# A decoder layer on one core: third normalisation and router by halves, counts in PSUM, shared expert by chunk

### What does this kernel compute?

```python
x = x + attention(layernorm(x))            # 16 heads, decayed scores
x = x + cross_attention(layernorm(x), ctx) # 64 context rows, 16 heads
xf = layernorm(x).reshape(2048, 256)
shared = silu(xf @ Sg) * (xf @ Su) @ Sd    # hidden size 256
probs = softmax(xf @ Wr)                   # 16 experts
topk_p, topk_i = top_k(probs, 2)
for each expert e:                         # hidden size 128
    routed += silu(xf @ Wg[e]) * (xf @ Wu[e]) @ Wd[e] * weight_of(e)
out = x + routed + shared
```

### What does the change do?

The third normalisation's statistics and roots are taken by half inside the cross pipeline. POOL normalises halves 0 to 5, DVE halves 6 and 7. PE transposes the halves and runs the router by half, the first ones ahead of the last `cross_values` and `cross_project`; ACT copies each transposed half once, and the router reads that copy. DVE makes the choices in two parts of eight tiles. `picked` becomes bf16, and the counts before each tile are summed in PSUM by matmuls that write all later tiles' columns, in place of sixteen adds on DVE. The two gate-up groups of the first chunk stand between the router and the counts. The shared expert goes chunk by chunk with both halves of its channels, summed in PSUM, so that there are four adds into the residual in place of eight. The scatters go by choice, then by tile. The exponentials of the router weights move behind the tile loop.

```diff
+            # POOL, behind the loop of the second normalisation
+            for h in range(NH - 2):
+                pool.wait_ge(s_ln3, 1 if h < 3 else 2)
+                for i in range(HT * h, HT * (h + 1)):
+                    nm = nc.gpsimd.tensor_scalar(xe[:, i, :], resid[:, i, :], mv[:, i, 0:1], rstd[:, i:i + 1],
+                                                 ALU.subtract, ALU.mult)
+                nm.then_inc(s_n3, 1)
-            pool.wait_ge(s_place, 1)
-            for t in range(TILES):
-                for r in range(TOPK):
+            for r in range(TOPK):
+                pool.wait_ge(s_place, r + 1)
+                for t in range(TILES):
                     nc.gpsimd.indirect_dma_start(x_slots, ...)
...
+            def router(h):
+                g = h // (NH // 2)
+                pe.wait_ge(s_fT, h + 1)
+                after(pe, s_res2, NH * g)
+                for i in range(HT * h, HT * (h + 1)):
+                    for k in range(KD):
+                        mm = nc.tensor.matmul(ps[:, 6 - 2 * g, ...], fT[:, k, i * P:(i + 1) * P], wr_sb[:, k, :], ...)
+                mm.then_inc(s_lg_ps, 1)
+            def counts(g):
+                pe.wait_ge(s_picked, g + 1)
...
+                for t in range(TILES // 2 * g, TILES // 2 * (g + 1)):
+                    later = slice(0 if t == 0 else t, TILES + 1)
+                    nc.tensor.matmul(ct[:, later, :], ones_bf[:],
+                                     picked[:, t:t + 1, :].to_broadcast([P, TILES + 1 - t, E_ROUTED]),
+                                     start=(t == 0), stop=False)
+                if g == 1:
+                    nc.tensor.matmul(ct[:, 0:TILES, :], not_before[:], picked, start=False, stop=True).then_inc(s_count_ps, 1)
...
+            def down(c):
+                pe.wait_ge(s_hid, KD * (c + 1))
...
+                for t in range(CT):
+                    for m in range(KD):
+                        mm = nc.tensor.matmul(ps[:, 4 + t // 2, (t % 2) * D:(t % 2 + 1) * D],
+                                              hid[c % 2][:, m, t * P:(t + 1) * P], wcur[:, m, 4 * F:],
+                                              start=(m == 0), stop=(m == KD - 1))
...
-            for h in range(-2, NH + 2):
+            for h in range(-2, NH + 1):
...
+            expert_in(0)
+            expert_in(1)
+            cross_values(NH - 1)
+            for h in range(2, 6):
+                expert_in(h)
+            router(0)
+            cross_project(NH - 1)
+            expert_in(6)
+            for h in range(1, 5):
+                router(h)
+            expert_in(7)
+            for h in range(5, NH):
+                router(h)
+            gate_up(0, 0)
+            gate_up(1, 0)
+            counts(0)
+            counts(1)
+            gate_up(0, 1)
+            gate_up(1, 1)
+            down(0)
...
+            down(2)
+            down(3)
             destinations()
-            shared_half(1)
...
             # ACT, in the cross loop
+                if h == 5:
+                    for k in range(3):
+                        half_root3(k)
+                if h == 7:
+                    bring_in(ACT.Sqrt, 3)
+                    for k in range(3, 6):
+                        half_root3(k)
...
             # DVE, cross_stats of a half
                     tile_stats(i, i)
+                nc.vector.drain()
+                for i in range(HT * h, HT * (h + 1)):
+                    nc.vector.bn_aggr(mv[:, i, :], stats[:, i, :])
+                nc.vector.drain()
+                nc.vector.tensor_scalar(std[:, HT * h:HT * (h + 1)], mv[:, HT * h:HT * (h + 1), 1], EPS, None, ALU.add)\
+                    .then_inc(s_var3, 1)
...
             # DVE, in and behind the cross loop
+                if h == 4:
+                    rstd3(0, 3)
+                    tables()
+                if h == 5:
+                    rstd3(3, 6)
+            rstd3(7, 8)
+            normed3(7, 4)
+            choices(0)
+            choices(1)
+            hidden(0, 0)
-            for t in range(TILES):
-                nc.vector.drain()
-                nc.vector.tensor_tensor(before[:, t + 1, :], before[:, t, :],
-                                        ps[:, 5, TE + t * E_ROUTED:TE + (t + 1) * E_ROUTED], ALU.add)
...
+            hidden(0, 1)
...
+            hidden(1, 0)
+            hidden(1, 1)
+            accumulate(0)
+            some_hot(0)
...
```

More of the change, by code:

```diff
@@ L213, in decoder_layer @@
         over = table(4 * TE, E_ROUTED, E_ROUTED)
-        before = table(5 * TE, TILES + 1, E_ROUTED)
         ended = table(6 * TE + E_ROUTED, SLOT_TILES, E_ROUTED)
@@ L550, in _ @@
         def _(pe):
-            for s in (s_xnT_ps, s_q_ps, s_kv_ps, s_lat_ps, s_k_ps, s_v_ps, s_sc, s_pT_ps, s_o_ps, s_gu):
+            for s in (s_xnT_ps, s_q_ps, s_kv_ps, s_lat_ps, s_k_ps, s_v_ps, s_sc, s_pT_ps, s_o_ps):
                 pe.sem_inc(s, 1)
-            pe.sem_inc(s_y, RING)
             def transposes(src, first=0):
@@ L854, in _, with expert_in @@
             pe.wait_ge(s_sel, 3)
-            for h in range(-2, NH + 2):
+            T3_BANK = (6, 7, 0, 1, 2, 3, 0, 5)
+            def expert_in(h):
+                if h < NH - 2:
+                    pe.wait_ge(s_n3, h + 1)
+                else:
+                    pe.wait_ge(s_n3v, h + 1 - (NH - 2))
+                if h == 1:
+                    pe.wait_ge(s_xq, NH)
+                if h == 2:
+                    pe.wait_ge(s_xp, NH)
+                if h == 6:
+                    pe.wait_ge(s_fT, 3)
+                if h == 7:
+                    pe.wait_ge(s_xoT, NH)
+                for k in range(KD):
+                    for t in range(HT):
+                        mm = nc.tensor.transpose(ps[:, T3_BANK[h], k * HW + t * P:k * HW + (t + 1) * P],
+                                                 xe[:, HT * h + t, k * P:(k + 1) * P], ident[:])
+                mm.then_inc(s_T3, 1)
@@ new lines, in router @@
+            def router(h):
[3 more added lines that the diff above has]
+                for i in range(HT * h, HT * (h + 1)):
+                    for k in range(KD):
+                        mm = nc.tensor.matmul(ps[:, 6 - 2 * g, i % (TILES // 2) * E_ROUTED:(i % (TILES // 2) + 1) * E_ROUTED],
+                                              fT[:, k, i * P:(i + 1) * P], wr_sb[:, k, :], start=(k == 0), stop=(k == KD - 1))
+                mm.then_inc(s_lg_ps, 1)
@@ new lines, in counts @@
+            def counts(g):
+                pe.wait_ge(s_tri, 2)
+                pe.wait_ge(s_picked, g + 1)
+                if g == 0:
+                    pe.wait_ge(s_fT, 2)
+                ct = ps[:, 7, 0:(TILES + 1) * E_ROUTED].rearrange("p (t e) -> p t e", e=E_ROUTED)
+                for t in range(TILES // 2 * g, TILES // 2 * (g + 1)):
[5 more added lines that the diff above has]
+                    nc.tensor.matmul(ct[:, 0:TILES, :], not_before[:], picked, start=False, stop=True).then_inc(s_count_ps, 1)
@@ new lines, in gate_up @@
+            def gate_up(m, c):
+                pe.wait_ge(s_wcur[m], 48)
+                pe.wait_ge(s_fT, HT * (c + 1))
+                after(pe, s_hid, KD * (c - 1) + m + 1)
+                if c == 0:
+                    pe.wait_ge(s_fT, 7)
+                for a in range(2):
+                    for k in range(KD):
+                        mm = nc.tensor.matmul(ps[:, 2 * m + a, :], wcur[:, m, (2 * a + k) * F:(2 * a + k + 1) * F],
+                                              fT[:, k, c * CHUNK:(c + 1) * CHUNK], start=(k == 0), stop=(k == KD - 1))
+                mm.then_inc(s_gu, 1)
@@ new lines, in down @@
+            def down(c):
+                pe.wait_ge(s_hid, KD * (c + 1))
+                if c == 0:
+                    pe.wait_ge(s_fT, NH)
+                    pe.wait_ge(s_lg, 2)
+                after(pe, s_acc, c)
+                for t in range(CT):
[3 more added lines that the diff above has]
+                                              start=(m == 0), stop=(m == KD - 1))
+                mm.then_inc(s_y, 1)
@@ L873, in _ @@
                     cross_project(h - 2)
[L876 to L879, removed]
             expert_in(0)
[L882 to L892, removed]
@@ L895, in counts @@
[L895 to L914, removed]
@@ new lines, in _ @@
+            router(0)
[13 more added lines that the diff above has]
+            down(0)
+            gate_up(0, 2)
+            gate_up(1, 2)
+            down(1)
+            gate_up(0, 3)
@@ L1007, in _ @@
             pe.wait_ge(s_wres, 48 * E_ROUTED)
-            pe.wait_ge(s_acc, RING + 2 * NCHUNK)
+            pe.wait_ge(s_acc, NCHUNK)
+            pe.wait_ge(s_dest, 1)
             for j in range(3):
@@ L1020, in _ @@
         def _(act):
-            for s in (s_std, s_xnT, s_q, s_kv, s_lat, s_k, s_v, s_prob, s_pT, s_silu):
+            for s in (s_std, s_xnT, s_q, s_kv, s_lat, s_k, s_v, s_prob, s_pT):
                 act.sem_inc(s, 1)
@@ L1174, in cross_exp, with half_root3, expert_in @@
```

(202 more changed lines are left out.)

65 lines of the change are left out of this document (25 added, 40 removed).

### What does the profiler show before the change?

The page is one execution under the profiler, slowest core; times in us unless marked ns, Lnnn a source line. Parts: engine busy times, 40 slices in busy tenths (PEclk is TensorE's granted clock), DMA queues, the critical chain, the costliest instruction groups (busy, mean ns, idle before and its releaser), DMA issues.

```text
span 764.6 us, 14609 instructions
## 1 busy us (share of the span) xinstructions
PE 599.8 (78%) x4741; PEld 339.1 (44%) x4742; DVE 353.8 (46%) x1001; ACT 408.5 (53%) x530; POOL 260.1 (34%) x271
## 2 busy tenths in 40 slices
PE   0799815999999999999986899866464298899950
PEld 0444402334444444444445677646432146666630
DVE  1507992333443343333332678764464243444435
ACT  2134325999999999999992556423200002333316
POOL 3015633971980694000003332100057300444440
PEclk9999956999999999999998999995578589999985
DMA  9800005555555555555536500000012201434428
GB/s 270 294 0 0 1 0 91 93 91 85 94 89 96 95 94 89 95 94 94 92 77 187 146 1 3 2 1 0 0 62 104 82 1 39 134 124 129 132 96 296
DMA packets 53291, 66.36 MB, mean 87 GB/s; under 512 B 10593, under 2 KB 44386, under 8 KB 53250
## 3 DMA queue, kind: packets, MB, share of 16 engines
q1 hardware_dynamic: 47346, 53.40, 32.2%
q0 software_dynamic: 3792, 10.36, 3.7%
q10 hardware_dynamic: 2112, 2.10, 0.8%
HBM read 22.04 MB, written 18.61 MB: 53 GB/s over the span
## 4 chain that ended last, share of the span: by engine, by line
PE 50%; SPq 15%; DVE 13%; DMA 7%; issue 5%; ACT 4%; another core or an unknown queue 4%; POOL 1%; DVEq 0%; ACTq 0%; POOLq 0%
SPq L375 14%; PE ps L667 9%; PE ps L679 7%; PE ps L972 6%; DMA kstack<-parts 5%; PE ps L912 3%; PE ps L987 3%; PE ps L566 2%; PE ps L767 2%; PE ps L784 2%; PE ps L889 2%; PE ps L847 2%; PE ps L964 1%; PE ps L559 1%
## 5 line engine op out<-in xcount | busy, mean ns | idle before, releaser
L1432 DVE TENSOR_TENSOR ps<-ps,within 128x128 f32<-128x128 f32 x256 | 75.7, 296 | 168.2 <-PE ps L667 163.8
L667 PE MATMUL ps<-qstack,kstack 96*128 96x512 bf16 (+3 forms) x704 | 136.1, 328 | 18.4 <-DMA kstack<-parts 18.2
L1114 ACT ACTIVATE pT<-ps,shift 128x1024 f32<-128x1024 f32 x128 | 136.9, 1126 | 16.0 <-PE ps L667 15.1
L667 PEld LDWEIGHTS ps<-qstack,kstack 96*128 96x128 bf16 x704 | 58.9, 99 | 90.6 <-issue 19.4
L679 PE MATMUL ps<-pT,vcur 128*32 128x256 f32 x1024 | 80.9, 388 | 0.0
L545 POOL DMA_INDIRECT y_tok<-ftmp,dest_i x47 | 44.9, 954 | 93.7 <-DVE ftmp L1751 93.1
L527 POOL TENSOR_SCALAR xn<-resid,mv,rstd 128x256 f32<-128x256 f32 x16 | 19.4, 1221 | 156.8 <-DVE rstd L1544 156.8
L1114 ACT ACTIVATE xn<-ps,shift 128x1024 f32<-128x1024 f32 x64 | 71.5, 1117 | 1.7 <-PE ps L667 0.8
L1114 ACT ACTIVATE xnT<-ps,shift 128x1024 f32<-128x1024 f32 x64 | 71.6, 1119 | 0.2 <-PE ps L679 0.2
L539 POOL DMA_INDIRECT x_slots<-val,place_i x32 | 31.5, 984 | 87.7 <-DVE place_i L1662 78.2
L972 PE MATMUL ps<-parts,xnT 128*128 x188 | 52.6, 403 | 6.1 <-issue 5.1
(11 more groups left out here) (283 smaller groups left out, 1046.6 us busy)
## 6 DMA issues: line engine op xcount, KB each, us to landing
qstack<-parts SPq DMA_DIRECT2D x192, 64.0 KB, 2.3
kstack<-parts SPq DMA_DIRECT2D x192, 64.0 KB, 2.4
x_slots<-wcur SPq DMA_DIRECT2D x1, 6016.0 KB, 20.8
kT<-x_slots SPq DMA_DIRECT2D x47, 128.0 KB
resid<-in_x_dram SPq DMA_DIRECT2D x4, 512.0 KB, 5.5
parts<-in_L_ffn_Wg_dram SPq DMA_DIRECT2D x16, 128.0 KB, 2.3
parts<-in_L_ffn_Wu_dram SPq DMA_DIRECT2D x16, 128.0 KB, 2.3
parts<-in_L_ffn_Wd_dram SPq DMA_DIRECT2D x16, 128.0 KB, 2.4
```

The costliest lines, as they stand in the source:

```text
L667: mm = nc.tensor.matmul(ps[:, score_bank(g3, kt) + g, a - lo:z - lo], kstack[:, r, 1 - sign, kt * P:(kt + 1) * P], qstack[:, r, sign, a:z] ...
L1114: nc.scalar.activation(pT_ring[kt % 4], two_banks(score_bank(g3, kt)).rearrange("p a n -> p (a n)"), ACT.Exp, bias=shift[:]).then_inc(s_ex ...
L1432: nc.vector.tensor_tensor(blk, blk, within[:], ALU.mult).then_inc(s_diag, 1)
```

### How long did it take before?

| | before |
|---|---|
| median of 3 runs | 761.14 us |
| profiled execution, its own time | 766.68 us |
| its span | 764.6 us |
| busy PE, DVE, ACT, POOL | 599.8, 353.8, 408.5, 260.1 us |
| granted TensorE clock, mean of the span | 0.903 |
| granted clock 500 to 510, 510 to 520, 520 to 560 us | 1.00, 0.73, 0.50 |
| granted clock 560 to 570, 570 to 580 us | 0.71, 1.00 |
| PE busy 580 to 590, 590 to 600 us | 2.25, 0.00 us |

### What was predicted before the run?

It took the path through the first scatter, the scatters and the shared expert to the first tile as the bound: tiles near 594 to 597 instead of 640, about 43 us saved, then 120 us unchanged; 719 us, range 707 to 743.

### Faster or slower?

Change in run time: -3.2%.

The changed kernel takes 739.32 us (median of 4, 734.92 to 741.42) against 763.0 us of the kernel before in the same comparison (760.27 to 767.52): ratio 0.9676, 95% interval 0.9606 to 0.9746. That is 23.7 us less, where 42 were forecast (719 against 761.14); the time lies in the upper part of the range of 707 to 743.

What follows compares the result with a forecast made beforehand.

Steps and rivals of the forecast that it cites:

- The first scatter: First scatter of token rows, at 560.75 before, was forecast near 548, 13 us earlier.
- charged 4 us to the cross pipeline: In the cross attention, more DVE work and two activation-table loads on ACT were estimated to cost 4 us.
- The listed terms: Behind the last add: half's normalisation, router about 9 us, choices 4, two gate-up groups about 8, counts 3, table chain 5.
- the choices, charged with 4 us: Between router and first scatter, the half of the choices left behind the last add was to take 4 us.
- The step that failed: Shared matmuls, 32.9 + 16.8 us begun near 531, end near 585; tiles start near 594 to 597 instead of 640.
- the overlap with the scatters: Shared expert was to end near 585, within scatters ending near 589, with loads following; about 43 us saved at tile start.
- the 29.93 us stop of ACT before: Before the fourth chunk's silu ACT idled 29.93 us until 605.92, though its matmuls ended near 580; release unnamed.
- the likeliest case: The forecast of 719 us, with the shared expert ending within the scatters and no unnamed hold.
- its doubt: Unnamed hold catches ACT or DVE early in the shared expert; up to 30 us waits for the scatters' end, near 745.
- A small term that was missed: Tile loop and tail, from the first expert tile to the end, were to stay at 120 us.
- The exponentials moved to the end: Router-weight exponentials moved behind the tile loop were to hide behind the result loads.

### Why was the prediction right on the direction and too high on the gain?

**Cause of the gain.** The kernel is 23.7 us faster because the first scatter starts 13.95 us earlier (560.75 to 546.80) and because less of the shared expert is left behind the scatters: from the last one's end to the first expert tile it takes 24.09 us in place of 38.69. Beside the scatters ACT, DVE and PE stop for a long time with no named release: in the changed kernel DVE waits from 570.8 to 591.9 us. With the scatters replaced by direct stores in both kernels, which takes this stop away, the change is worth 22.65 us (741.14 to 718.49 us, the latter in one execution): the stores start at 558.93 and at 545.45 (13.5 us), and from the first store to the first expert tile it takes 56.5 us before and 44.3 us after (12.2 us); the rest of the kernel takes 3.3 us longer. The 12.2 us match three gate-up groups that now run ahead of the first store, two at 531.09 for 9.09 us and one at 541.19 for 3.60 us, where the kernel before had none. That split is read from the traces; no run moved those groups alone. The order by chunk is not the cause: with the shared expert put back to the old order alone the kernel took 736.5 us.

**The first scatter was forecast well.** The prediction let normalisation, transposes and half of the choices leave the stretch between the cross attention and the first scatter, charged 4 us to the cross pipeline, and came to 548. It was 546.80; the cross attention's end moved by 5.7 us, the rest of the stretch shrank from 44.63 to 24.98 us. The close match is in part luck. The listed terms add up to 549.1 us before the normalisation of a half, which had no figure. Normalisation and router took 9.9 us, the two gate-up groups 8.8, the counts 1.4 in place of 3, and the table chain up to the scatter 4.9; the choices, charged with 4 us, took no time of their own, as DVE made them beside matmuls of the router and of the gate-up groups.

**The step that failed: the shared expert was to end near 585, within the scatters, and the tiles to start near 594 to 597.** They start at 611.71. The work was sized well: with all scatters behind the shared expert its matmuls ended at 580.6. What failed is the overlap with the scatters: ACT and DVE stood still beside them for over 21 us, up to 4.3 us behind the last one, with half of the down groups and the destinations left. The prediction saw the 29.93 us stop of ACT before, which ended just behind the scatters, and let the likeliest case be without it; its doubt, that the stop would come again with a time near 745, was closer to what came. The stop is no chance of the old program. It belongs to the scatters: with half of them left out it ended 22 us earlier and the kernel took 717.32 us; with all of them behind the shared expert no wait was left without a named release; with 64 more instructions at the head of the programs of PE, ACT and DVE it stayed before the same add and silus, and the kernel took 734.11 us. Its cost is 22.4 us before (763.57 to 741.14) and 20.8 us after (739.32 to 718.49), so the change took little or nothing off it; single executions of the changed kernel differ by up to 6.5 us. That is where the forecast gain went: 18.3 of the 42 us are missing, and the stop is 20.8 of the changed kernel's time. That the changed kernel without the stop came to 718.49 us, next to the forecast of 719, is luck: its tiles started at 589.76 and not near 594 to 597, and the rest took 126.9 us and not 120.

**A small term that was missed.** The time from the first tile to the end was to stay at 120 us. In the traces it grew from 124.24 to 127.99 us; the 120 came from a median of 761.14 us and a start of the tiles in an execution with a span of 764.6. Counted from the first tile, the first result scatter starts 1.5 us later than before and the last one 3.2 us later. In the first 5 us of the tile loop the granted clock was 1.00 (2.4 GHz) before (first line) and 0.50 (1.2 GHz) after (second line; the third is the next stretch after):

```profile
640.30:645.30 5.00, 3.67 (x18) 2.56 (x19) 0.78 (x3) 1.95 (x6) 0.00 (x0) 1.00 0.26 79
611.70:616.70 5.00, 4.73 (x13) 3.44 (x14) 1.18 (x6) 1.40 (x4) 0.00 (x0) 0.50 0.27 79
616.70:621.70 5.00, 4.76 (x24) 3.49 (x24) 1.66 (x7) 1.82 (x6) 0.69 (x1) 0.93 0.17 52
```

(Columns: stretch, its length, busy time and instructions of PE, weight loads, DVE, ACT and POOL, granted clock, DMA share, GB/s.) Before, PE had come from nearly unbroken shared matmuls (19.00 us busy from 620 to 640); now it comes from single destination matmuls with gaps. PE issues 13 matmuls in the first 5 us, where it issued 18 before. That goes with the first 1.5 us; what made up the rest within the loop was not found.

The exponentials moved to the end did not quite hide. From the last result scatter's start to the first scaling it took 7.8 us before (first two lines) and 8.4 us after (last two), and what the scaling waited for last was a load before and the routing weights (`wtop`) that DVE finishes after:

```profile
739.30 0.96 POOL L545 DMA_INDIRECT y_tok<-ftmp,dest_i  x1 [0.30 <-issue]
747.12 1.70 ACT L1268 ACTIVATE val<-val,wtop 128x256 f32<-128x256 f32 x4 [11.62 <-DMA val<-y_tok]
...
713.81 0.96 POOL L556 DMA_INDIRECT y_tok<-ftmp,dest_i  x1 [0.30 <-issue]
722.22 1.70 ACT L1326 ACTIVATE val<-val,wtop 128x256 f32<-128x256 f32 x4 [1.08 <-DVE wtop L1843]
```

**What stays open.** Why indirect transfers from POOL delay completions on other engines was not found. The delay is not there at once: the first late signal followed the first scatter by some 16 us, before and after. Direct stores with twice the bytes do not cause it, but they differ from the scatters in the issuing engine, the addressing and the queue, and these were not separated. No run changed the pause between the scatters. The kernel has a second series, though: its 47 result scatters are of the same size and follow each other by 2.0 us on average in the tile loop, and from 612 to 740 us no wait of the changed kernel is put down to an unnamed release. Whether the longer pause is the reason was not tested.

### What carries over to other kernels?

Suspect a long unnamed wait that ends just behind a series of indirect transfers from POOL to belong to that series, and test it by leaving half of the transfers out. In this kernel it came with 32 scatters 1.27 us apart and not with the 47 of the tile loop, so it does not follow from indirect transfers as such. With such a series on the path, what counted here is when it starts and how much work is left when it ends: the work moved ahead of its start and the earlier start were worth 23.7 us, and the order of the work beside it nothing (736.5 against 739.3 us). When a trace shows a wait whose cause has no name, put its repetition into the likeliest case and not into the doubts.

### What did the runs show of the hardware?

- Beside 32 indirect scatters at 1.27 us each, signals came late: DVE's add waited 21.14 us for sums that were there. With the shared expert in its old order DVE took 11.02 us over a drain between two of its own instructions.
- The scatters themselves kept their pace: 41 us for 32 with engines stopped, at work, or with nothing beside them (582.90 to 623.79 us with all of them behind the shared expert).
- 64 direct stores of 128 KB went at some 260 GB/s beside the same matmuls and delayed none of them.
- 47 result scatters of the same size, 2.0 us apart on average, left no unnamed wait from 612 to 740 us.
